# Attention weights by one score pass and a DMA transpose, in a fused attention and feed-forward kernel

**Trace summary.** The page is one execution under the profiler, slowest core; times in us unless marked ns, Lnnn a source line. Parts: engine busy times, 40 slices in busy tenths (PEclk is TensorE's granted clock), DMA queues, the critical chain, the costliest instruction groups (busy, mean ns, idle before and its releaser), DMA issues.

```text
span 646.7 us, 11445 instructions; the slowest of 8 cores (639.6 to 646.7 us)
## 1 busy us (share of the span) xinstructions
PE 573.4 (89%) x4241; PEld 317.9 (49%) x4241; DVE 385.1 (60%) x645; ACT 326.3 (50%) x336; POOL 19.3 (3%) x29
## 2 busy tenths in 40 slices
PE   0677778979889999999999999999999999999894
PEld 0454546455455555555454545555455545444441
DVE  3556665646457575667676675757566666555333
ACT  2434665965435545545454444554554645444443
POOL 1022120000000000000000000000000000000000
PEclk9888986979899999999999999999999999999898
DMA  8999999980563744555554637374445243334131
GB/s 217 285 300 264 267 264 244 230 197 9 144 163 102 151 134 107 144 130 160 118 147 135 164 104 189 109 155 140 117 123 138 90 119 82 102 98 135 50 130 65
DMA packets 92343, 97.37 MB, mean 151 GB/s; under 512 B 54129, under 2 KB 72178, under 8 KB 92290
## 3 DMA queue, kind: packets, MB, share of 16 engines
q1 hardware_dynamic: 87410, 78.83, 45.3%
q0 software_dynamic: 4880, 17.83, 11.5%
HBM read 59.08 MB, written 16.78 MB: 117 GB/s over the span
## 4 chain that ended last, share of the span: by engine, by line
PE 66%; ACT 10%; DVE 8%; issue 8%; DMA 6%; SPq 1%; DVEq 0%; ACTq 0%
PE pd L619 25%; PE pd L355 13%; PE pd L599 8%; PE pd L439 7%; PE pm L540 5%; ACT lns L633 3%; DMA kA<-kT 3%; DMA cos_b<-wk 3%; PE pm L462 3%; DVE nm L469 3%; PE pm L554 3%; ACT lns L636 2%; DVE t L562 2%; DVE ss L631 2%; ACT PT L546 1%
## 5 line engine op out<-in xcount | busy, mean ns | idle before, releaser
L619 PE MATMUL pd<-cos_b,xnT 128*128 128x512 bf16 x512 | 123.3, 385 | 0.0
L619 PE MATMUL pd<-sin_b,xnT 128*128 128x512 bf16 x512 | 118.4, 379 | 3.0 <-ACT rr L626 1.8
L469 DVE TENSOR_REDUCE nm<-pm 128x4 f32<-128x1024 f32 x64 | 78.2, 1222 | 30.1 <-PE pm L462 29.5
L546 ACT ACTIVATE PT<-pm 128x1024 bf16<-128x1024 f32 x64 | 65.4, 1022 | 42.2 <-PE pm L540 42.0
L619 PEld LDWEIGHTS pd<-sin_b,xnT 128*128 128x128 bf16 x512 | 47.9, 97 | 57.1 <-issue 6.4
L619 PEld LDWEIGHTS pd<-cos_b,xnT 128*128 128x128 bf16 x512 | 48.6, 99 | 53.1 <-issue 6.5
L355 PE MATMUL pd<-xnT,wq_b 128*128 128x256 bf16 x512 | 68.6, 291 | 2.7 <-DVE wq_b L213 1.8
L608 DVE TENSOR_TENSOR xr_sb<-pd,xr_sb 128x1024 f32<-128x1024 f32 x32 | 39.1, 1222 | 51.5 <-PE pd L599 51.5
L355 PE MATMUL pd<-xnT,wk_b 128*128 128x256 bf16 x512 | 65.3, 284 | 3.8 <-ACT wk_b L211 3.8
L641 DVE TENSOR_TENSOR xr_sb<-xr_sb,lns 128x1024 f32<-128x1024 f32 x32 | 39.2, 1225 | 49.5 <-ACT lns L636 49.5
L439 PE MATMUL pd<-wv_b,xnT 128*128 128x512 bf16 x256 | 65.5, 391 | 0.0
(11 more groups left out here) (90 smaller groups left out, 534.5 us busy)
## 6 DMA issues: line engine op xcount, KB each, us to landing
x_sb<-x SPq DMA_DIRECT2D x32, 512.0 KB, 5.3
xr_sb<-x SPq DMA_DIRECT2D x16, 1024.0 KB, 5.9
y<-xr_sb SPq DMA_DIRECT2D x32, 512.0 KB, 2.7
qA<-qT SPq DMA_DIRECT2D x32, 128.0 KB, 2.5
kA<-kT SPq DMA_DIRECT2D x32, 128.0 KB, 2.9
xr_sb<-wq SPq DMA_DIRECT2D x2, 1024.0 KB, 12.0
cos_b<-wk SPq DMA_DIRECT2D x2, 1024.0 KB, 17.8
sin_b<-wv SPq DMA_DIRECT2D x2, 1024.0 KB, 19.2
```

Source lines behind the costliest of these rows:

```text
L469: T["nm", a] = m0free[0] = dve.put(lambda e: e.reduce_max(nm[:, o:o + 4], M0[:, :].rearrange("p (g c) -> p g c", c=256), axis=AX.X, negate ...
L546: T["PT", a] = m0free[0] = act.put(lambda e: e.activation(PT[:, 1024 * q:1024 * q + 1024], M0[:, :], AF.Exp, scale=0.125), sig=True)
L619: t = pe.put(lambda e, kt=kt: e.matmul(Dp[k][:, 512 * half:512 * half + 512], xt[:, 256 * kt + 128 * u:256 * kt + 128 * u + 128], w_b[:, 1 ...
```

**Timings so far.**

| what | before |
|---|---|
| median of 3 runs | 646.35 us (646.18 to 647.29) |
| profiled execution: its time, and the span of its slowest core | 648.46 us, 646.7 us |
| busy: TensorE / weight load / VectorE / ScalarE | 573.4 / 317.9 / 385.1 / 326.3 us |
| from 454 to 491 us: TensorE, VectorE, ScalarE busy of 37 us | 36.09, 25.05, 18.52 us |
| the same stretch: granted TensorE clock, DMA share | 1.00, 0.48 |
| from 622 to 647 us: TensorE busy of 25 us | 15.70 us |
| chain that ended last | PE 66%, ACT 10%, DVE 8%, issue 8%, DMA 6% |

**Reference program.**

```python
x = L0_attn_x                                   # (8, 4096, 1024) f32
xn = _layernorm(x, axis=-1)
# attention: 8 heads of 64, segments of 256, scan over 16 segments
    sq = elu(q_s) + 1.0
    att_mem = sq @ mem / (sq @ z)
    sk = elu(k_s) + 1.0
    mem = mem + einsum('bhlk,bhlv->bhkv', sk, v_s)
    z = z + sk.sum(...)
    att_dot = softmax(einsum('bhik,bhjk->bhij', q_s, k_s) * scale, axis=-1)   # scale = 1/8
    att = gate * att_mem + (1.0 - gate) * (att_dot @ v_s)
# feed-forward
    real = xn @ cos(theta + theta_noise)
    imag = xn @ sin(phi + phi_noise)
    ffn = sqrt(real * real + imag * imag)
return x + att_all_segments @ Wo + ffn
```

**Change tried.** From segment 3 on (`TP = 3`) the second score pass is gone: no copies to qA and kA, no split of the shift, no shift rows, no `p` blocks. ScalarE takes the exponentials from the first pass in PSUM, in blocks of 128x256 (one head each, with the negated maximum as the bias of each row), into natural tiles Pn, which take the memory of qA and kA. A DMA transpose for each half of the heads and each half of the queries (`z0` to `z3`) turns them into PT. The queries are kept as q/8, so the exponentials need no scale; the elu branch is adapted (exp(q - ln 8), max(q/8, 0) + 1/8), which leaves the memory's quotient as it is. The gated values get a second buffer from segment 4 on, in a staging tile that is free by then. The orders of the fourth, the full and the last steps are new.

```diff
+TP = 3
+LN8 = float(np.log(8.0))
...
-    qA = sbt("qA", [128, 2048], BF16)
-    kA = sbt("kA", [128, 2048], BF16)
+    Pn = [sbt(f"Pn{u}", [128, 2048], BF16) for u in range(2)]
+    qA, kA = Pn
...
+        if n == 6:
+            pool.after(T["fw", 6])
+            T["vg1"] = pool.put(lambda e: e.memset(stg[0][:, 0:528].bitcast(BF16), 1.0), sig=True)
...
-            T["qT", b] = act.put(lambda e: e.activation(qT[b % 2][:, :], Dp[k][:, :], AF.Identity), sig=True)
-            act.after(T.get(("sq", b - 1)))
-            T["eq", b] = dfree[k] = act.put(lambda e: e.activation(eq[:, :], Dp[k][:, :], AF.Exp), sig=True)
+            T["qT", b] = act.put(lambda e: e.activation(qT[b % 2][:, :], Dp[k][:, :], AF.Identity, scale=0.125), sig=True)
+            act.after(T.get(("sq", b - 1)), T["cb"])
+            T["eq", b] = dfree[k] = act.put(lambda e: e.activation(eq[:, :], Dp[k][:, :], AF.Exp, bias=cb[:, 4:5]), sig=True)
...
     def copies(b):
+        if b >= TP:
+            return
...
     def v_gate(b):
-        dve.after(T["v1", b], T["g"], T.get(("AV", b - 1)))
+        vg_4 = vg_of(b)
+        dve.after(T["v1", b], T["g"], T.get(("AV", b - 2 if b >= TURN else b - 1)))
...
         T["nm", a] = m0free[0] = dve.put(lambda e: e.reduce_max(
             nm[:, o:o + 4], M0[:, :].rearrange("p (g c) -> p g c", c=256), axis=AX.X, negate=True), sig=True)
+        if a < TP:
+            return
+        act.after(T["nm", a], T.get(("PT", a - 1, j)), T["ST", TP - 1])
+        for n in range(4):
+            h = 4 * p + n
+            bank, sl = h % 2, (h % 4) // 2
+            t = act.put(lambda e, h=h, g=2 * bank + sl: e.activation(
+                Pn[u][:, 256 * h:256 * h + 256], M0[:, 256 * g:256 * g + 256], AF.Exp,
+                bias=nm[:, o + g:o + g + 1]), sig=(n == 3))
+        T["P", a, j] = m0free[0] = t
+
+    def turn_p(a, j):
+        u, p = j // 2, j % 2
+        sp.after(T["P", a, j], T.get(("AV", a - 1, u)))
+        T["PT", a, j] = sp.dma(lambda e: e.dma_start_transpose(
+            PT[:, :].rearrange("p (g n) -> p g n", n=256)[:, 8 * p:8 * p + 8, 128 * u:128 * u + 128],
+            Pn[u][:, 1024 * p:1024 * p + 1024]), d_p[j])
...
     def attend(a, u):
-        pe.after(T["PT", a], T["vg", a], m0free[0])
+        vg_4 = vg_of(a)
+        if a < TP:
+            pe.after(T["PT", a])
+        else:
+            pe.after(T["PT", a, 2 * u], T["PT", a, 2 * u + 1])
+        pe.after(T["vg", a], m0free[0])
...
-    full = """s0 q0 x1- q1 q2 s1 st0 q3 mg1- k0 k1 s2 fin1- k2 k3 c0 s3 sh c1 c2 c3 sr ldr a0 v0 v1 a1 st1 v2 mu
-        lnsc elq v3 w0 elk w1 p0 d0 lnsh af0 d1 p1 af1 d2 d3 t0 p2 w2 w3 t1 p3 cp ldx e0 e1 av0 e2 e3 av1 n mg0
-        g0 vg g1 x0 g2 fin0 g3"""
+    full = """d0 mg1- d1 x1- d2 s0 d3 k0 st0 k1 k2 k3 st1 s1 lnsc q0 fin1- elk z1 q1 q2 q3 a0 lnsh c0 c1 a1 af0 t0 c2 c3
+        s2 af1 w0 z0 mg0 mu w1 v0 v1 n elq v2 v3 t1 s3 w2 vg w3 z2 g0 z3 g1 av0 g2 g3 e0 x0 fin0 e1 ldr
+        ldx e2 e3 av1"""
...
-    fourth = """s0 q0 x1- q1 q2 s1 st0 q3 d0- d1- s2 d2- d3- k0 s3 sh k1 k2 k3 mg0- sr a0 g0- g1- a1 fin0- g2- g3-
-        mu st1 lnsc elq v0 v1 v2 v3 mg1- p0 elk c0 c1 fin1- ldr lnsh af0 p1 c2 c3 af1 t0 w0 w1 p2 d0 d1 d2 d3 t1
-        p3 cp ldx e0 e1 av0 mg0 e2 e3 av1 n w2 w3 g0 vg g1 x0 g2 fin0 g3"""
-    last = """s0 c0 x1- c1 c2 s1 mg1- c3 d0 d1 s2 fin1- d2 d3 w0 s3 sh mg0 w1 e0 e1 sr ldr a0 e2 e3 fin0 a1
-        g0 g1 g2 g3 p0 w2 w3 mg1 p1 c0' c1' p2 fin1 c2' c3' p3 d0' d1' av0 d2' d3' av1 w0' w1' x0 mg0'
-        e0' e1' x1 fin0' e2' e3' g0' g1' g2' g3' w2' w3'"""
+    fourth = """q0 s0 q1 q2 st0 x1- st1 q3 d0- d1- d2- lnsc s1 lnsh d3- k0 k1 k2 z0 a0 k3 g0- z1 mg0- a1 mu g1- g2- g3- s2
+        c0 fin0- mg1- c1 c2 af0 c3 z2 v0 av0 v1 v2 fin1- v3 elq t0 w2 s3 w3 d0 elk d1 d2 d3 g0 af1 z3 ldx
+        x0 n g1 g2 ldr g3 vg w0 mg0 w1 t1 fin0 e0 e1 av1 e2 e3"""
+    last = """c0 s0 c1 c2 c3 z0 d0 mg1- a0 d1 s1 x1- d2 z1 d3 w0 fin1- s2 w1 g0 g1 s3 g2 g3 mg0 z2 z3 e0 e1 e2 av0 ldr
+        e3 w2 a1 fin0 w3 mg1 c0' c1' c2' c3' av1 d0' d1' d2' x1 d3' fin1 w0' mg0' w1' g0' g1' g2' g3'
+        fin0' e0' e1' x0 e2' e3' w2' w3'"""
```

More of the change, by code:

```diff
@@ L149, in build_nc @@
     zinit = sbt("zinit", [1, 260], BF16)
-    cb = sbt("cb", [128, 4], F32)
+    cb = sbt("cb", [128, 5], F32)
     Dp = [pst(f"pd{i}", [128, 1024]) for i in range(2)]
@@ L166, in build_nc @@
     d_t = [slot(f"d_t{i}") for i in range(5)]
+    d_p = [slot(f"d_p{i}") for i in range(4)]
     d_w = [slot(f"d_w{i}") for i in range(2)]
@@ L231, in build_nc @@
     pool.put(lambda e: e.memset(cb[:, 1:2], EPS))
+    pool.put(lambda e: e.memset(cb[:, 4:5], -LN8))
     T["cb"] = pool.put(lambda e: e.memset(cb[:, 2:3], 1e-19), sig=True)
@@ L378, in q_mm @@
             act.after(t, T.get(("S", b - 2)), *T.get(("qA", b - 2), ()))
-            T["qT", b] = act.put(lambda e: e.activation(qT[b % 2][:, :], Dp[k][:, :], AF.Identity), sig=True)
-            act.after(T.get(("sq", b - 1)))
-            T["eq", b] = dfree[k] = act.put(lambda e: e.activation(eq[:, :], Dp[k][:, :], AF.Exp), sig=True)
+            T["qT", b] = act.put(lambda e: e.activation(qT[b % 2][:, :], Dp[k][:, :], AF.Identity, scale=0.125), sig=True)
+            act.after(T.get(("sq", b - 1)), T["cb"])
+            T["eq", b] = dfree[k] = act.put(lambda e: e.activation(eq[:, :], Dp[k][:, :], AF.Exp, bias=cb[:, 4:5]), sig=True)
     def q_elu(b):
         dve.after(T["qT", b])
-        r = dve.put(lambda e: e.tensor_scalar(rq[:, :], qT[b % 2][:, :], 0.0, 1.0, ALU.max, ALU.add), sig=True)
+        r = dve.put(lambda e: e.tensor_scalar(rq[:, :], qT[b % 2][:, :], 0.0, 0.125, ALU.max, ALU.add), sig=True)
         dve.after(r, T["eq", b], T.get(("A", b - 1)))
@@ L391, in k_mm @@
             T["kk"] = dunit()
-            pe.after(T["wb", 2], T["wb", 3], dfree[T["kk"]])
+            pe.after(T["xnT", b, 0], T["xnT", b, 1], T["wb", 2], T["wb", 3], dfree[T["kk"]])
         k = T["kk"]
@@ L428, in build_nc, with vg_of @@
     v1_4 = v1[:, :].rearrange("p (u h c) -> p u h c", u=2, c=66)
-    vg_4 = vg[:, :].rearrange("p (u h c) -> p u h c", u=2, c=66)
+    vgs = [t.rearrange("p (u h c) -> p u h c", u=2, c=66) for t in (vg[:, :], stg[0][:, 0:528].bitcast(BF16))]
+    def vg_of(b):
+        return vgs[(b + 1) % 2 if b >= TURN else 0]
     def v_mm(b, n):
@@ L434, in v_mm @@
             T["kv"] = dunit()
-            pe.after(T["wb", 4], T["wb", 5], dfree[T["kv"]])
+            pe.after(T["xnT", b, 0], T["xnT", b, 1], T["wb", 4], T["wb", 5], dfree[T["kv"]])
         k = T["kv"]
@@ L448, in v_gate @@
     def v_gate(b):
-        dve.after(T["v1", b], T["g"], T.get(("AV", b - 1)))
+        vg_4 = vg_of(b)
+        dve.after(T["v1", b], T["g"], T.get(("AV", b - 2 if b >= TURN else b - 1)))
+        if b >= TURN:
+            dve.after(T["vg1"])
         om = omg[:, :].rearrange("p (h c) -> p h c", c=64)
@@ L546, in scores_t @@
         T["PT", a] = m0free[0] = act.put(lambda e: e.activation(
-            PT[:, 1024 * q:1024 * q + 1024], M0[:, :], AF.Exp, scale=0.125), sig=True)
+            PT[:, 1024 * q:1024 * q + 1024], M0[:, :], AF.Exp), sig=True)
     def attend(a, u):
-        pe.after(T["PT", a], T["vg", a], m0free[0])
+        vg_4 = vg_of(a)
[4 more added lines that the diff above has]
+        pe.after(T["vg", a], m0free[0])
         for h in range(8):
@@ L557, in attend @@
                     vg_4[:, kt, h, 0:65], start=(kt == 0), stop=(kt == 1)), sig=(h == 7 and kt == 1))
-        T["AV", a] = t
+        T["AV", a] = T["AV", a, u] = t
         dve.after(t)
@@ L672, in build_nc @@
         ops[f"p{n}"] = ("a", scores_t, n)
+        ops[f"z{n}"] = ("a", turn_p, n)
+        ops[f"z{n}-"] = ("a0", turn_p, n)
         ops[f"q{n}"] = ("b", q_mm, n)
@@ L685, in build_nc @@
         ops[f"av{u}"] = ("a", attend, u)
+        ops[f"av{u}-"] = ("a0", attend, u)
         ops[f"x{u}"] = ("a", att_turn, u)
```

**Effect.** The kernel now needs 7.9% less time.

The changed kernel takes 596.4 us against 647.5 us: a ratio of 0.9206 (95% interval 0.919 to 0.9222), 51 us less where 26 us less was forecast. The profiled executions, 646.7 and 594.6 us on their slowest cores, differ by 52.1 us. Two of the ten executions of the changed kernel, 679 and 684 us with one die at a lower granted clock, are left out of the ratio.

The account below looks back on a forecast made before the run. TensorE was taken to set the pace in the steady segments. From 646.4 us, 29 us of removed work came off and 3 us of new waits were added, giving 620 us, between 608 and 638 us.

Parts of the forecast that it names:

- The removed work: Segments 3 to 15: second score pass 2.0 us a segment plus the shift's two transposes 0.2 us; 13 x 2.2 = 29 us saved.
- TensorE sets the pace in the steady segments: Steady segments: TensorE is busy 36.09 of 37 us between 454 and 491 us, at the full granted clock.
- stay about the same: Steady stretch: TensorE's 8.7 us wait for the score tile remains, as the new orders spread the four score blocks further apart.
- 3 us for new waits: Whole kernel, above all around the first and last segments: an allowance of 3 us in all for new waits.
- The forecast's rival: Every segment: TensorE waits 3.0 us, half a transpose's landing, before the attention product; 10 us added, 657 us; slower given 0.09.
- ScalarE and the DMA engines would bear the added work: Each segment: sixteen exponentials take 6.5 us against 4.1 us on half-idle ScalarE; four DMA transposes, 6.0 us each, are covered.

**Why the time fell twice as far as forecast.**

The new way, below, is the change without its orders: one score pass, exponentials from it, and DMA transposes.

The main cause has two halves. The removed work gave about what was forecast: some 2.2 us a segment, 29 us in 13 segments. Of the other 23.5 us between the two profiles, some 21 us were waits of TensorE (17.5 us) and slow matmuls behind two of them (3.3 us) that are gone in the changed kernel; the forecast had left the waits as they were, and had even added 3 us. That the order of work decides over such waits is shown by runs: the kernel before took 10 us less when one addition was moved and nothing else, and the new way in the orders of the kernel before took 713.6 us.

1. **That TensorE sets the pace in the steady segments was right.** It was busy 372.4 of 383 us there before, and 346.0 of 346 us after.

2. **That the second score pass and the shift's transposes cost 2.2 us a segment was about right.** Put back as dead work that nothing waits for, the sixteen matmuls lengthened a step of the changed kernel by 1.74 us and the whole kernel by 18.3 us over 12 segments (614.7 us). In the kernel before, the first block took 0.26 us more than the others (0.70 against 0.44 us), and the transposes held TensorE for 0.21 us (from 446.78 us to the next work at 446.99 us): 1.74 + 0.26 + 0.21 = 2.2 us. The last two terms are read from the timeline alone. TensorE's busy time in the eleven full steps agrees: it fell from 372.6 to 347.4 us, 2.3 us a step.

3. **The step that failed: the forecast held that TensorE's wait of 8.7 us for the score tile would "stay about the same".** It fell to nothing. In ten of the eleven full steps of the kernel before, the second score block waited for the first block's maximum, 0.87 us on average. The maximum stood in VectorE's queue behind the last addition of the step before, and that addition waited for ScalarE's magnitude, the square root of the feed-forward. In the step that began at 433.79 us, the first scores were there at 434.18 us:

```profile
435.21 1.23 DVE L641 TENSOR_TENSOR xr_sb<-xr_sb,lns 128x1024 f32<-128x1024 f32 x1 [1.82 <-ACT lns L636]
...
436.35 1.22 DVE L469 TENSOR_REDUCE nm<-pm 128x4 f32<-128x1024 f32 x1
...
437.71 0.40 PE L462 MATMUL pm<-kT,qT 64*128 64x256 bf16 x4 [0.81 <-DVE nm L469]
```

The second pass is not what causes this: with that one addition moved behind the maximum in the full steps and the two next to them, and the second pass as before, the kernel took 637.1 us, 10 us less, and no wait for a maximum was left after 140 us. The Trainium skill, "PSUM — Partial Sum Buffer", section "Engine vs sequencer instructions", says that the queues of ScalarE and VectorE are strict first-in, first-out. The trace agrees: VectorE stood idle for 1.82 us ahead of the addition, with the scores ready for 1.03 us of it, and the maximum came only behind the addition.

4. **The steps at both ends were not looked into.** The forecast gave them 2.2 us each like any other, and put its 3 us for new waits mainly there. They gave 8.2 and 7.8 us. In step 3 TensorE waited 2.64 us for an exponential that stood in ScalarE's queue behind the magnitude of the feed-forward, and 1.76 us until ScalarE had read a feed-forward block out of PSUM; in the last step the same two kinds of wait took 3.04 and 0.88 us, with 1.2 us of others. In both, the eight matmuls of 512 columns behind the longest wait took 3.09 and 3.39 us where such eight take 1.89 us. These are the rows around the longest wait of the last step, whose scores had been ready since 596.3 us, the timeline and two windows of the kernel before:

```profile
598.92 1.06 ACT L636 ACTIVATE lns<-lns 128x1024 f32<-128x1024 f32 x1
599.88 1.01 ACT L546 ACTIVATE PT<-pm 128x1024 bf16<-128x1024 f32 x1
...
601.03 0.83 PE L540 MATMUL pm<-qA,kA 80*128 80x256 bf16 x4 [3.04 <-ACT PT L546]
...
601.65 3.39 PE L619 MATMUL pd<-cos_b,xnT 128*128 128x512 bf16 x8
```

```profile
598.00:601.00 3.00, 0.00 (x0) 0.00 (x1) 0.86 (x1) 2.79 (x3) 0.00 (x0) 1.00 0.00 0
602.00:604.00 2.00, 2.00 (x6) 0.76 (x5) 0.00 (x0) 0.98 (x1) 0.00 (x0) 0.50 0.65 262
```

TensorE did nothing from 598 to 601 us, and from 602 to 604 us it was granted 0.50 of full speed, the lower of its two levels, 1.2 GHz. The Trainium skill, "TensorE: Matmul & The Clock Gate", section "What's actually happening", says that the throttled state is the default and that activity releases it; these rows agree, and from 605.31 us eight such matmuls took 1.89 us again.

These two long waits stood ahead of blocks of the second pass, which the change removes. Removing it does not save them by itself: with only the orders of these two steps put back, and no second pass in them, TensorE waited 16.2 us there for exponentials, transposed weights and the like, and the kernel took 614.7 us. The second pass with new orders in these steps was not run, so what each gave here alone stays open.

5. **The sum.** Removed work 13 x 2.2 = 28.6 us. Waits: the full steps 9.7 us (8.7 us for maxima and 1.0 us of others), step 3 4.4 us, the last step 5.1 us, less 1.7 us of waits left in the changed kernel: 17.5 us. Slow matmuls behind the two long waits: 3.3 us, counting the score blocks there too. Together 49.4 of the 52.1 us between the two profiles. Some 2.7 us stay unassigned, 2.0 of them in the eleven full steps, which gave 35.9 us where removed work and waits make 24.2 + 9.7 us; their cause is open.

6. **The forecast's rival, that the transposes hold up the attention product and the kernel takes 657 us, did not come, but was real.** It is the orders that keep it away. With the new way in the orders of the kernel before, the kernel took 713.6 us, 10% more than before: from 140 us on TensorE waited 62.9 us for exponentials ahead of score blocks and 20.8 us for transposed weights, and its clock was 0.52 in 3 us behind one of these waits (449 to 452 us). With only the fourth and the last order put back it took 614.7 us. In the changed kernel a score block and the next stand 4.8 us apart or more in a full step (405.12 and 409.91 us are the closest), so that the maximum of 1.22 us and the exponentials of 1.57 us fit between, and the attention product comes late enough for the transposes.

7. **That ScalarE and the DMA engines would bear the added work was right.** Four exponentials of 128x256 took 1.55 to 1.57 us together, 6.3 us a segment where 6.5 us was the estimate. The DMA share rose from 0.50 to 0.66 in the steady stretch, and the input's loads landed later, in 8.3 us against 5.3 us by the pages' medians, with no wait on TensorE.

**What to carry to other kernels.**

Before pricing what a change takes out of the leading engine's queue, list that engine's waits in the whole trace, the first and last steps too, and ask of each whether the change's new order still has it: here that was worth some 21 us beside the 29 us of the removed work. A cheaper way that makes a shared tile's chain longer (here maximum, then four exponentials, then a transpose) paid here only where the work was set apart so that each link found cover; the same code lost 10% in the old order and won 8% in the new one. And a wait in an in-order queue can come not from the work that is waited for, but from an unrelated instruction ahead of it: moving one addition gave 1.5% here.

**What the runs showed of the hardware that was not expected.**

- A wait of TensorE can cost more than its length, and its length alone does not decide. Behind waits of 2.64 and 3.04 us eight matmuls took 1.2 and 1.5 us longer, at a clock of 0.56 (168.8 to 171.5 us) and 0.50 (602 to 604 us). Behind a wait of 2.52 us the clock was still 1.00 (440 to 444 us, new way in old orders); behind the next long one, of 2.45 us, which came 9 us later with one of 0.47 us between, it was 0.52. And behind a wait of 2.94 us in the new way with only the fourth and last orders put back it was still 1.00 (148.7 to 151.4 us).
- The 52 new DMA transposes raised the packets of under 512 bytes from 54,129 to 108,001 in the whole kernel, and in the middle they still landed in 3.3 us by the median, beside loads and stores. In the old orders the same transposes took 5.3 us (40 of them, 200 to 600 us).
